# A decoder layer on one core: the order of work at four stage ends of a hand-scheduled kernel

## The chip, the cores and the metric

The kernel runs on one core of a Trainium2 chip. The metric is the device time of one execution in microseconds (us). A core has TensorE (PE, matmuls and transposes), VectorE (DVE), ScalarE (ACT), GpSimd (POOL) and SyncE (SP, which issues the DMAs here). Each engine runs its own list of instructions in order; they meet at semaphores.

## The reference

Four sequences of 1024 tokens by 256 features go through three pre-norm blocks, in float32.

```python
x = x + _L0_attn_ref(_layernorm(x), wq, wk, wv, wo)            # 16 heads of 16, distance attention
x = x + _L0_xattn_ref(_layernorm(x), ctx_768, Wq, Wk, Wv, Wo, bo)  # 77 context rows, 16 heads
x = x + _L0_ffn_ref(_layernorm(x), Wr, br, W1, b1, W2, b2)      # top-1 of 8 experts
...
attn = softmax(-arccosh(1 + 2 * |q - k|^2 / ((1 - |q|^2)(1 - |k|^2))))
...
top1 = argmax(x.mean(axis=1) @ Wr + br)        # one expert for a whole sequence
out = relu(x @ W1[top1] + b1[top1]) @ W2[top1] + b2[top1]
```

The expert of a sequence depends on the mean of the third LayerNorm over all its tokens, so its weights can only be fetched once the last token is normalised.

## The kernel before

The code is written by hand: each engine has one function that issues its instructions in program order, and `after(engine, name, n, b)` makes the engine wait until semaphore `name` has been raised n times within sequence b. Nothing else orders the work. A sequence is one `batch(b)` on each engine, and consists of these stages.

- **The quads** (L480 to L488 on ACT, L804 to L811 on DVE, L363 on POOL, L1173 to L1187 on PE): 64 steps of self-attention of sequence b, and between them the two expert matmuls of sequence b-1 (L1123 the hidden layer, L1146 the output). Whether the keys and queries allow the quick form is decided by a flag that DVE computes (L657 to L663). Each engine loads it (`load_flag`, L231) and branches. On PE the quick form is the first body, `pe.If(fast == 1)`, and the general form stands behind it in `pe.Else()`, so that the quick form ends in a jump over the general one (L1296).
- **The cross-attention**: for each of T = 8 tiles of 128 tokens `x_scores` (PE, L1258), `x_shift` and `x_sum` (DVE, L865 to L881), `x_exp` (ACT, L554), `x_turn` (PE transposes, L1272), `p_out` (ACT copies of them, L548), `x_weigh` (PE, L1286) and `x_residual` (DVE, L888, with the tile's LayerNorm statistics, L604). Inside it lies the second LayerNorm of the later half of the tokens: its statistics end on DVE, ACT takes the root (`layer_norm_std(1)`, L432), and DVE normalises (L616). On ACT that root stands ahead of `p_out` of tile 0.
- **The exchange**, where sequence b ends its cross-attention and sequence b+1 begins: `front_transposes` (PE, L1059) and `front_transposed` (ACT, L441) turn the normalised next sequence, `front_qk` (PE, L1072) makes its queries and keys in four pairs of tiles, `front_squares` (ACT, L449) and `front_features` (DVE, L631 to L655) make the attention features of each pair. The PSUM bank of a pair is free when DVE has read it (`qk_out`). The third LayerNorm of sequence b runs between: statistics and root (L608, L432), L616, `transpose_x(1, p)` on PE (L1050), `xT_out` on ACT (L436), the sums over tokens on DVE (L929), the router matmul (L1369), and the choice of the expert (L932 to L934), after which SP fetches its weights (L303 to L307). Then come `front_v` (L1081), `front_turns` (L1087 and L1100 on PE, L461 on ACT) and `front_gmat` (L1110).
- **The tail**, after sequence 3: no next sequence lies beside the third LayerNorm, the router, the fetch of the weights, the hidden layer and the output matmuls.

The tiles of the third LayerNorm and of the next sequence share one buffer, `x_hat`, which lies where W1 goes later; so DVE normalises sequence b only when PE has turned all of sequence b+1.

## Time and profile before

| | us |
|---|---|
| median of 3 runs | 1563.38 (1560.63 to 1564.72) |
| the profiled execution | 1564.93 |
| its span, first to last instruction | 1563.1 |

| engine | busy, us | share of the span |
|---|---|---|
| PE, matmuls | 1425.0 | 91% |
| PE, weight loads beside them | 724.1 | 46% |
| DVE | 1010.6 | 65% |
| ACT | 879.6 | 56% |
| POOL | 639.3 | 41% |

The mean granted clock of PE is 0.973 of full speed. In the profiled execution the quads of sequence 0 run from about 114 to 286 us, its cross-attention to 386, the exchange to 439; the next two sequences take 365 us each; the tail begins at about 1480 us. Times below are us from the start of the span. A timeline row reads: start, length, engine, line, operation, what it writes and reads, how many, and in brackets the engine's idle time just before it and what ended that. A float32 matmul leaves two records, a transpose one. "issue" is idle time in which the engine waited for nothing that the profile shows; PEldq and SPq are sequencers, which run ahead of their engines.

### The profile page before, as it was taken

The numbers are of one execution on the slowest core, as the hardware profiler recorded it, in microseconds if no ns is written. First come the engines' busy times: TensorE is split into PE (matmuls) and PEld (weight loads), VectorE is DVE, ScalarE is ACT, GpSimd is POOL, SyncE is SP. The second block draws the span as 40 slices with busy tenths as digits, with TensorE's granted clock in tenths as the row PEclk, the third lists the DMA queues.
The fourth block names the chain that finished last, engine by engine and source line by source line (L and its number), as shares of the span: only waits on it lengthen the run. The fifth ranks groups of instructions, "written<-read, shape, count | busy, mean of one in ns | idle before, by whom it ended". The sixth has DMA issues, their size and how long they took to land.

```text
span 1563.1 us, 19984 instructions
## 1 busy us (share of the span) xinstructions
PE 1425.0 (91%) x7824; PEld 724.1 (46%) x7824; DVE 1010.6 (65%) x1540; ACT 879.6 (56%) x928; POOL 639.3 (41%) x334
## 2 busy tenths in 40 slices
PE   7898998799899999989899999989899999979978
PEld 5562222477542333467552233367662233347736
DVE  2248999667457788667647778657637778756521
ACT  4448999423458777623257877732337877743210
POOL 1008889200048768310027768610007767711010
PEclk9998999899999999999999999999999999999989
DMA  5720000000300000100110000010030000000010
GB/s 163 253 92 1 1 1 1 2 0 1 123 1 1 1 1 15 43 0 1 58 66 1 1 1 14 1 42 1 8 115 1 0 1 14 1 16 0 1 57 27
DMA packets 37362, 44.10 MB, mean 28 GB/s; under 512 B 5549, under 2 KB 34561, under 8 KB 37249
## 3 DMA queue, kind: packets, MB, share of 16 engines
q1 hardware_dynamic: 37249, 42.60, 8.5%
q8 instruction: 70, 1.15, 0.3%
q14 instruction: 43, 0.35, 0.1%
HBM read 28.31 MB, written 14.29 MB: 27 GB/s over the span
## 4 chain that ended last, share of the span: by engine, by line
PE 72%; ACT 9%; issue 7%; DVE 6%; POOL 4%; DMA 1%; SPq 0%; ACTq 0%; POOLq 0%; DVEq 0%
PE PS L1173 13%; PE PS L1286 10%; PE PS L1187 9%; PE PS L1258 9%; PE PS L1123 7%; PE PS L1146 7%; ACT arena_t L480 4%; PE PS L1072 4%; POOL arena_t L363 3%; PE PS L1183 2%; PE PS L1110 2%; PE PS L1200 2%; PE PS L1081 2%; PE PS L1272 2%; PE PS L1100 2%
## 5 line engine op out<-in xcount | busy, mean ns | idle before, releaser
L363 POOL TENSOR_TENSOR arena_t<-arena_t 128x1024 f32<-128x1024 f32 x256 | 550.4, 2153 | 386.9 <-DVE arena_t L806 384.2
L488 ACT ACTIVATE arena_t<-arena_t 128x2048 f32<-128x2048 f32 x256 | 488.5, 1912 | 4.1 <-POOL arena_t L363 2.3
L806 DVE TENSOR_SCALAR arena_t<-PS 128x1024 f32<-128x1024 f32 x256 | 311.0, 1215 | 22.1 <-PE PS L1173 22.1
L1173 PE MATMUL PS<-kq 18*128 18x512 f32 x2048 | 293.8, 643 | 27.6 <-ACT arena_t L480 13.4
L1187 PE MATMUL PS<-arena_t,v_aug 128*32 128x512 f32 x2048 | 272.8, 606 | 2.9 <-ACT arena_t L488 2.8
L480 ACT ACTIVATE arena_t<-PS 128x512 f32<-128x512 f32 (+1 forms) x256 | 180.1, 703 | 168.2 <-PE PS L1173 168.2
L804 DVE TENSOR_SCALAR arena_t<-PS 128x512 f32<-128x512 f32 x192 | 131.3, 684 | 122.5 <-PE PS L1173 121.8
L1173 PEld LDWEIGHTS PS<-kq 18*128 18x128 f32 x2048 | 81.1, 183 | 212.1 <-ACT arena_t L480 153.3
L1286 PE MATMUL PS<-arena_m,arena_a 128*128 128x256 f32 (+1 forms) x640 | 153.0, 398 | 4.2 <-ACT arena_a L548 4.2
L1258 PE MATMUL PS<-arena_m,xT 128*128 128x308 f32 x512 | 142.2, 431 | 13.7 <-issue 7.8
L548 ACT ACTIVATE arena_a<-PS 128x512 f32<-128x512 f32 (+1 forms) x96 | 46.9, 523 | 173.0 <-PE PS L1272 171.9
L811 DVE TENSOR_TENSOR arena_t<-arena_t 128x512 f32<-128x512 f32 x192 | 141.8, 739 | 0.0
L1286 PEld LDWEIGHTS PS<-arena_m,arena_a 128*128 128x128 f32 (+1 forms) x640 | 126.2, 201 | 24.7 <-issue 3.9
L1187 PEld LDWEIGHTS PS<-arena_t,v_aug 128*32 128x32 f32 x2048 | 40.7, 108 | 194.0 <-issue 163.0
L339 POOL MEMSET arena_a<- 128x3328 f32 (+1 forms) x8 | 14.7, 1834 | 283.1 <-PE PS L1286 219.9
L1123 PE MATMUL PS<-xT,arena_w 128*128 128x512 f32 x256 | 124.8, 620 | 3.3 <-ACT b_sb L466 2.6
L1146 PE MATMUL PS<-arena_w,arena_a 128*128 128x256 f32 x512 | 125.2, 390 | 0.9 <-DVE arena_a L675 0.9
L1258 PEld LDWEIGHTS PS<-arena_m,xT 128*128 128x128 f32 x512 | 98.3, 194 | 50.8 <-issue 19.5
L1146 PEld LDWEIGHTS PS<-arena_w,arena_a 128*128 128x128 f32 x512 | 92.7, 189 | 57.4 <-issue 47.0
L865 DVE TENSOR_REDUCE pmax<-PS 128x16 f32<-128x1232 f32 x32 | 46.1, 1441 | 90.7 <-PE PS L1258 90.4
L1123 PEld LDWEIGHTS PS<-xT,arena_w 128*128 128x128 f32 x256 | 45.3, 192 | 80.9 <-issue 69.1
L1072 PE MATMUL PS<-wqkvT,arena_t 128*128 128x512 f32 x128 | 66.3, 673 | 16.7 <-DVE arena_a L644 13.5
(108 smaller groups left out, 1272.6 us busy)
## 6 DMA issues: line engine op xcount, KB each, us to landing
arena_w<-in_L_ffn_W_dram SPq DMA_DIRECT2D x8, 1024.0 KB, 8.3
m_cols_dram<-kq SPq DMA_DIRECT2D x8, 616.0 KB, 6.6
n_rows_dram<-kq SPq DMA_DIRECT2D x16, 308.0 KB
arena_m<-m_cols_dram SPq DMA_DIRECT2D x4, 1232.0 KB, 5.5
arena_m<-n_rows_dram SPq DMA_DIRECT2D x4, 1152.0 KB, 8.3
x<-in_x_dram SPq DMA_DIRECT2D x4, 1024.0 KB, 6.8
out_dram<-x SPq DMA_DIRECT2D x8, 512.0 KB, 3.1
arena_a<-in_L_xattn_Wq_dram SPq DMA_DIRECT2D x1, 1024.0 KB, 10.7
```

The lines of the kernel that those rows point to most:

```text
L363: pool.tensor_tensor(zt, zt, zt, ALU.mult).then_inc(sem["z_sq_pair"], 1)
L480: act.activation(root[:, q % NBUF, 0:n * QW], PS[:, 0:n, :].rearrange("p j q -> p (j q)"), ACT.Square, bias=1.0).then_inc(sem["squared"], 1)
L488: act.activation(root[:, q % NBUF, :], root[:, q % NBUF, :], ACT.Sqrt, bias=-1.0).then_inc(sem["rooted"], 1)
L804: dve.tensor_scalar(z_second, PS[:, 1, :], 0.0, 1.0, ALU.max, ALU.add).then_inc(sem["z_second"], 1)
L806: dve.tensor_scalar(root[:, q % NBUF, 2 * QW:4 * QW], PS[:, pair_bank(q):pair_bank(q) + 2, :].rearrange("p j q -> p (j q)"), 0.0, 1.0, ALU ...
L811: dve.tensor_tensor(z_second, z_second, z_second, ALU.mult).then_inc(sem["z_sq_second"], 1)
L1123: mm = pe.matmul(bank, W1_sb[:, c, ft * P:(ft + 1) * P], xT[:, c, half * 512:(half + 1) * 512], start=(c == 0), stop=(c == CT - 1))
L1146: last = pe.matmul(place, hT[:, f, t * P:(t + 1) * P], W2_sb[:, f, :], start=(f == 0), stop=(f == FT - 1))
L1173: mm = pe.matmul(PS[:, bank, :], kT[j * S:j * S + NF, g, kt * P:(kt + 1) * P], qT[j * S:j * S + NF, g, qh * QW:(qh + 1) * QW], start=True, ...
L1187: mm = pe.matmul(acc[j * S:(j + 1) * S, :], v_aug[:, kt, 4 * g + j, :], root[:, q % NBUF, j * QW:(j + 1) * QW], start=False, stop=(kt == T ...
L1258: last = pe.matmul(PS[:, i, 0:4 * NK], xT[:, c, t * P:(t + 1) * P], Mb[:, c, 4 * i * NK:4 * (i + 1) * NK], start=(c == 0), stop=(c == CT - 1))
L1286: last = pe.matmul(PS[:, 6 + t % 2, 0:C], pT[0:n, t % 2, k, :], Nb[0:n, k, :], start=(k == 0), stop=(k == PT - 1))
```

## The change

Seven edits, all of them of order or place; the arithmetic stays.

1. In the cross-attention ACT takes the second LayerNorm's second root ahead of `p_out` of tile 1, not of tile 0, and DVE does `x_sum(1)` ahead of the normalising that needs it.
2. The third LayerNorm is made in two parts, tiles 0 to 5 and tiles 6 and 7, each with its own statistics wait, root and reciprocal, into a buffer of its own, `x_hat3`, which lies where W2 goes later.
3. In the exchange PE makes the first pair's queries and keys once the first of the four copies is there (other PSUM banks, `front_tr_place`), and runs pairs 1 and 2 ahead of the router matmul. DVE makes the features of pair 0 ahead of the token sums, and those of pair 1 ahead of the choice of the expert.
4. `front_gmat` leaves the exchange: groups 0 and 1 stand ahead of the branch, groups 2 and 3 in both bodies. On PE the bodies change places, so that the quick form is the second one and a jump over the general form now stands at its start. PE's wait for the flag ahead of the second turn goes (another PSUM bank).
5. SP fetches b1 first, then W1 in two loads, the first 256 columns (W1_FIRST = 2 tiles) and the other 768; PE waits for them apart.
6. In the tail the transposes of tiles 0 to 5 stand ahead of `x_weigh(7)`, and the output matmuls of a tile begin when its own hidden parts are there.
7. The last store is cut: tiles 4 to 6, and tile 7 alone.

```diff
 ACT
                 x_exp(0)
-                layer_norm_std(1, slice(TH, T), b)
                 for t in range(1, T + 1):
-                    if t == T and b + 1 < B:
-                        front_std(b + 1)
+                    if t == 2:
+                        layer_norm_std(1, slice(TH, T), b)
+                    if t == T:
+                        if b + 1 < B:
+                            front_std(b + 1)
+                        layer_norm_std(2, LN3_TILES[0], b)
...
 DVE
                 norm_aggregate("stats", 0, TH, T)
+                x_sum(1)
                 norm_scale("std", 1, 0, TH, T, b)
                 for t in range(TH, T):
                     norm_tile(xb, "xhat", 0, t)
-                x_sum(1)
...
+                def norm_third(i):
+                    tiles = LN3_TILES[i]
+                    norm_scale("std", 2 + i, 0, tiles.start, tiles.stop, b)
+                    for t in range(tiles.start, tiles.stop):
+                        norm_tile(xb, "xhat", 0, t, x_hat3)
+
+                def sum_third(i):
+                    tiles = LN3_TILES[i]
+                    after(dve, "xt", TH + tiles.stop // 2, b)
+                    dve.tensor_reduce(xsum[:, i, :], xT[:, :, tiles.start * P:tiles.stop * P], AX, ALU.add
+                                      ).then_inc(sem["xs"], 1)
...
-                norm_scale("std", 2, 0, 0, T, b)
+                norm_aggregate("stats", 0, EARLY, T)
+                norm_third(1)
                 if b + 1 < B:
-                    after(dve, "f_tr", TH, b + 1)
-                else:
-                    after(dve, "tr", TH, b)
-                for t in range(T):
-                    norm_tile(xb, "xhat", 0, t)
-                for half in range(2):
-                    after(dve, "xt", TH + 2 * (half + 1), b)
...
+                    front_features(b + 1, range(1))
+                for i in range(2):
+                    sum_third(i)
+                if b + 1 < B:
+                    front_features(b + 1, range(1, 2))
                 after(dve, "rsc", 1, b)
...
                 if b + 1 < B:
-                    front_features(b + 1)
+                    front_features(b + 1, range(2, TH))
+                    front_flag(b + 1)
                     front_gm(b + 1)
 PE
-                    elif p == 0:
-                        after(pe, "f_xt", TH, b)
+                    else:
+                        after(pe, "f_xt", 1 if p == 0 else TH, b)
...
-                    if n == 1:
-                        after(pe, "flag", 1, b)
...
+                front_gmat(b, range(2))
                 fast = load_flag(pe, b)
-                with pe.If(fast == 1):
...
+                with pe.If(fast == 0):
+                    front_gmat(b, range(2, G))
...
+                with pe.Else():
+                    front_gmat(b, range(2, G))
+                    for q in range(QUADS + LAG):
...
-                x_weigh(T - 1)
-                after(pe, "pt_out", 3 * T, b)
                 if b + 1 < B:
+                    x_weigh(T - 1)
                     front_transposes(b + 1)
                     front_qk(b + 1, range(1))
-
-                for p in range(TH):
-                    transpose_x(1, p, b)
-                if b + 1 < B:
-                    front_qk(b + 1, range(1, 2))
+                    for p in range(TH):
+                        transpose_x(1, p, b)
+                    front_qk(b + 1, range(1, 3))
+                else:
+                    for p in range(TH - 1):
+                        transpose_x(1, p, b)
+                    x_weigh(T - 1)
+                    transpose_x(1, TH - 1, b)
...
-            hidden_done(B - 1)
+            after(pe, "w2_in", PER["w2_in"], B - 1)
             for t in range(T):
...
+                if t == TH:
+                    after(pe, "h_dve", FT, B - 1)
                 for part in range(4):
+                    if t == 0:
+                        after(pe, "h_act", 2 * part + 2, B - 1)
 SP
-                sp.dma_start(W1_sb, W1[bass.ds(e, 1)].rearrange("a (c p) f -> p (a c) f", p=P)).then_inc(sem["w1_in"], 16)
-                sp.dma_start(b1_rows[:, :], b1[bass.ds(e, 1)].rearrange("a (f p) -> (a f) p", p=P)).then_inc(sem["w1_in"], 16)
+                sp.dma_start(b1_rows[:, :], b1[bass.ds(e, 1)].rearrange("a (f p) -> (a f) p", p=P)).then_inc(sem["b1_in"], 16)
+                first = W1_FIRST * P
+                sp.dma_start(W1_sb[:, :, 0:first], W1[bass.ds(e, 1), :, 0:first]
+                             .rearrange("a (c p) f -> p (a c) f", p=P)).then_inc(sem["w1_first_in"], 16)
+                sp.dma_start(W1_sb[:, :, first:FF], W1[bass.ds(e, 1), :, first:FF]
+                             .rearrange("a (c p) f -> p (a c) f", p=P)).then_inc(sem["w1_in"], 16)
...
-            store_out(B - 1)
-            sp.wait_ge(stored, 32 * B)
+            store_out(B - 1, (0, TH, T - 1, T))
+            sp.wait_ge(stored, 32 * B + 16)
```

**ACT at the start of the cross-attention.** L432 is the root, L548 the copies `p_out`, L554 the exponential, L436 `xT_out`; in the changed kernel these are L445, L562, L568 and L449. Before:

```order
L554 ACT_TABLE_LOAD
L554 ACTIVATE arena_t<-arena_t 128x1232 [waits s_shifted]
L432 ACT_TABLE_LOAD
L432 ACTIVATE std<-meanvar 128x4 [waits s_stats]
L548 ACTIVATE arena_a<-PS 128x512 [waits s_ptr] x2
L548 ACTIVATE arena_a<-PS 128x256 [waits s_ptr]
L554 ACT_TABLE_LOAD
L554 ACTIVATE arena_t<-arena_t 128x1232 [waits s_shifted]
```

and now:

```order
L568 ACT_TABLE_LOAD
L568 ACTIVATE arena_t<-arena_t 128x1232 [waits s_shifted]
L562 ACTIVATE arena_a<-PS 128x512 [waits s_ptr] x2
L562 ACTIVATE arena_a<-PS 128x256 [waits s_ptr]
L568 ACTIVATE arena_t<-arena_t 128x1232 [waits s_shifted]
L445 ACT_TABLE_LOAD
L445 ACTIVATE std<-meanvar 128x4 [waits s_stats]
L562 ACTIVATE arena_a<-PS 128x512 [waits s_ptr] x2
L562 ACTIVATE arena_a<-PS 128x256 [waits s_ptr]
L449 ACTIVATE xT<-PS 128x2x256 [waits s_tr] x2
L568 ACT_TABLE_LOAD
```

The root has gone behind the copies of tile 0 and the exponential of tile 1; the number of table loads stays three.

**PE in the exchange and at the branch.** Before:

```order
L1286 MATMUL PS<-arena_m,arena_a 128x256 x10
L1059 MATMUL PS<-ident,arena_w 128x128 x16
L1072 MATMUL PS<-wqkvT,arena_t 128x512 x4
L1050 MATMUL PS<-ident,arena_w 128x128 x16
L1072 MATMUL PS<-wqkvT,arena_t 128x512 x4
L1369 MATMUL PS<-Wr_sb,xsum 1x8 x4
L1072 MATMUL PS<-wqkvT,arena_t 128x512 x8
L1081 MATMUL PS<-wqkvT,arena_t 128x256 x16
L1087 MATMUL PS<-ident,norm_low 1x128
L1100 MATMUL PS<-ident,arena_a 128x128 x64
L1110 MATMUL PS<-v_aug,arena_a 128x128 x32
L231 TENSOR_LOAD fast_flag
```

and now (L1110 is `front_qk`, L1088 `transpose_x`, L1412 the router, L1146 `front_gmat`):

```order
L1110 MATMUL PS<-wqkvT,arena_t 128x512 x4
L1088 MATMUL PS<-ident,arena_w 128x128 x16
L1110 MATMUL PS<-wqkvT,arena_t 128x512 x8
L1412 MATMUL PS<-Wr_sb,xsum 1x8 x4
L1110 MATMUL PS<-wqkvT,arena_t 128x512 x4
L1119 MATMUL PS<-wqkvT,arena_t 128x256 x16
L1125 MATMUL PS<-ident,norm_low 1x128
L1136 MATMUL PS<-ident,arena_a 128x128 x64
L1146 MATMUL PS<-v_aug,arena_a 128x128 x16
L241 TENSOR_LOAD fast_flag
L241 ISA x2
L1335 COMPARE_AND_BRANCH
```

Two pairs stand ahead of the router, one behind it, and half of the `front_gmat` matmuls have gone behind the branch.

**DVE in the exchange**, from the normalising of the third LayerNorm. Before:

```order
L616 TENSOR_SCALAR arena_w<-x,meanvar,rstd 128x256 x8
L929 TENSOR_REDUCE xsum<-xT 128x2 x2
L932 SCALAR_TENSOR_TENSOR route_s<-PS,br_sb 1x8
L933 MAX route_m<-route_s 1x8
L934 MAX_INDEX route_i<-route_m,route_s 1x8
L631 TENSOR_REDUCE norms<-arena_m 128x64
L636 TENSOR_SCALAR scale<-norms 128x2x16 x2
L641 RECIPROCAL scale<-scale 128x64
L644 TENSOR_TENSOR arena_a<-PS,scale 128x8x4x16 x2
```

and now:

```order
L636 TENSOR_SCALAR arena_w<-x,meanvar,rstd 128x256 x2
L651 TENSOR_REDUCE norms<-arena_m 128x64
L656 TENSOR_SCALAR scale<-norms 128x2x16 x2
L661 RECIPROCAL scale<-scale 128x64
L664 TENSOR_TENSOR arena_a<-PS,scale 128x8x4x16 x2
L941 TENSOR_REDUCE xsum<-xT 128x2 x2
L651 TENSOR_REDUCE norms<-arena_m 128x64
L656 TENSOR_SCALAR scale<-norms 128x2x16 x2
L661 RECIPROCAL scale<-scale 128x64
L664 TENSOR_TENSOR arena_a<-PS,scale 128x8x4x16 x2
```

The features of pair 0 have gone ahead of the sums, and those of pair 1 behind them, ahead of the choice of the expert.

## Rows read from the trace of the kernel before

**Rows 1.** The page: the chain that ended last by engine, and PE's instruction queue.
```profile
q8 instruction: 70, 1.15, 0.3%
...
PE 72%; ACT 9%; issue 7%; DVE 6%; POOL 4%; DMA 1%; SPq 0%; ACTq 0%; POOLq 0%; DVEq 0%
```

**Rows 2.** Stretches: length, busy PE, PEld, DVE, ACT, POOL (count), granted clock, DMA share, GB/s.
```profile
307.00:313.50 6.50, 5.14 (x13) 3.84 (x14) 3.53 (x9) 4.07 (x6) 4.52 (x1) 0.50 0.00 0
...
403.00:409.00 6.00, 5.66 (x7) 2.53 (x8) 3.87 (x11) 0.00 (x0) 0.00 (x0) 0.50 0.93 299
```

**Rows 3.** Timeline of PE in the cross-attention of sequence 0.
```profile
302.17 1.09 PE L1272 MATMUL PS<-ident,arena_t 128*128 128x128 f32 x8
307.80 0.69 PE L1272 MATMUL PS<-ident,arena_t 128*128 128x128 f32 x2 [4.53 <-ACT arena_a L548]
309.05 6.73 PE L1286 MATMUL PS<-arena_m,arena_a 128*128 128x256 f32 x20 [0.56 <-ACT arena_a L548]
...
322.89 4.49 PE L1286 MATMUL PS<-arena_m,arena_a 128*128 128x256 f32 x20
```

**Rows 4.** Timeline of ACT in the same stretch.
```profile
307.05 0.21 ACT L432 ACTIVATE std<-meanvar 128x4 f32<-128x4 f32 x1 [6.87 <-DVE meanvar L608]
```

**Rows 5.** Timeline of PE in the first exchange.
```profile
389.06 3.70 PE L1072 MATMUL PS<-wqkvT,arena_t 128*128 128x512 f32 x8 [0.84 <-ACT arena_t L441]
...
394.37 1.15 PE L1050 MATMUL PS<-ident,arena_w 128*128 128x128 f32 x8 [0.73 <-ACT xT L436]
...
403.34 9.93 PE L1072 MATMUL PS<-wqkvT,arena_t 128*128 128x512 f32 x16 [4.12 <-DVE arena_a L644]
```

**Rows 6.** Timeline of DVE in the first exchange.
```profile
394.83 2.56 DVE L929 TENSOR_REDUCE xsum<-xT 128x2 f32<-128x1024 f32 x2 [2.49 <-ACT xT L436]
...
399.80 1.19 DVE L631 TENSOR_REDUCE norms<-arena_m 128x64 f32<-128x1024 f32 x1
```

**Rows 7.** The chain in order of time, in the exchange and in the tail.
```profile
392.80 1.02 ACT arena_m L449
...
1496.02 4.32 DMA b_rows<-in_L_ffn_b_dram
```

**Rows 8.** Sequencers by line, ns min/median/max: PE's branch, POOL's, PE's flag load.
```profile
L1296 PEldq COMPARE_BRANCH  x8: 75/1670/3590, 112.3 to 1381.5; - x8
...
L359 POOLq COMPARE_BRANCH  x8: 34/38/40, 96.2 to 1376.2; - x8
...
L231 PEldq TENSOR_LOAD <-fast_flag x1: 318/318/318, 436.9 to 436.9; - x1
```

**Rows 9.** Timeline of PE at a branch, and where the quads end (sequences 0, 1, 3).
```profile
431.67 7.38 PE L1110 MATMUL PS<-v_aug,arena_a 128*128 128x128 f32 x64 [0.78 <-ACT kq L461]
...
288.59 6.08 PE L1258 MATMUL PS<-arena_m,xT 128*128 128x308 f32 x16 [2.57 <-issue]
...
654.89 4.38 PE L1258 MATMUL PS<-arena_m,xT 128*128 128x308 f32 x16 [1.06 <-issue]
...
1385.34 1.27 PE L1258 MATMUL PS<-arena_m,xT 128*128 128x308 f32 x4 [1.27 <-issue]
1388.59 5.07 PE L1258 MATMUL PS<-arena_m,xT 128*128 128x308 f32 x12 [1.98 <-issue]
```

**Rows 10.** Timeline of PE: the first queries and keys of sequence 0, and the tail.
```profile
72.35 7.13 PE L1072 MATMUL PS<-wqkvT,arena_t 128*128 128x512 f32 x16 [0.71 <-ACT arena_t L441]
...
1493.51 0.34 PE L1369 MATMUL PS<-Wr_sb,xsum 128*1 128x8 f32 x8 [1.94 <-DVE xsum L929]
...
1500.99 29.56 PE L1123 MATMUL PS<-xT,arena_w 128*128 128x512 f32 x64 [0.27 <-ACT b_sb L466]
1531.49 27.86 PE L1146 MATMUL PS<-arena_w,arena_a 128*128 128x256 f32 x128 [0.94 <-DVE arena_a L675]
```

**Rows 11.** Stretches in the tail: the fetch of the last W1, and the last store.
```profile
1496.50:1500.00 3.50, 0.00 (x0) 0.00 (x0) 0.00 (x0) 0.00 (x0) 0.00 (x0) 0.50 0.87 311
...
1560.90:1562.40 1.50, 0.00 (x0) 0.00 (x0) 0.00 (x0) 0.00 (x0) 0.00 (x0) 1.00 0.96 340
```

More of the change, by code:

```diff
@@ L624, in front_stats, with front_features @@
                         step(ins)
-            def front_features(b):
-                for p in range(TH):
+            def front_features(b, pairs):
+                for p in pairs:
                     tiles = slice(2 * p, 2 * p + 2)
@@ L960, in _ @@
                     heads += 1
[L961 removed]
+            front_features(0, range(TH))
+            front_flag(0)
             front_gm(0)
```

113 lines of the change are left out of this document (62 added, 51 removed).

## The prediction

> **What bounds the kernel now.** Read the page's chain first: TensorE (PE) holds 72% of it, "issue" 7%, ACT 9% [rows 1]. PE is the bound, so what can be won are the places where it stands still or runs at its lower clock. The list of who waited for whom and PE's timeline show four such places per sequence. Third, ask for the granted clock in stretches: it is 0.50, the lower of its two levels, in 307 to 313.5 us and in 403 to 409 us, both right behind a long idle time [rows 2]. So each of these waits is paid twice.
>
> - Cross-attention, once per sequence: PE stands 4.53 us for ACT's copies, then runs `x_weigh(0)` in 6.73 us where the next one takes 4.49 [rows 3]. ACT was not busy: it had stood 6.87 us in the root of the second LayerNorm, which waits for DVE's statistics, with the copies queued behind it [rows 4].
> - Exchange, three times: 0.84 us ahead of the first pair, 0.73 us inside the transposes, 4.12 us ahead of the third pair, whose two pairs then take 9.93 us where one takes 3.5 [rows 5]. DVE holds PSUM: it does the token sums and the routing before any features [rows 6].
> - The end of the quads: the jump over the general form. The branch takes 75 ns when it is not taken and up to 3590 ns when it is [rows 8]; PE is left idle 2.57 and 1.06 us in sequences 0 and 1, about 1 in 2, and 1.27 + 1.98 in 3 [rows 9].
> - The tail: nothing but the chain.
>
> **The change, part by part**, against the profiled execution's own 1564.93 us.
>
> *Second root (edit 1).* The statistics are there at 307.05 [rows 4]. PE's transposes of tile 0 begin at 302.17 [rows 3], so without the root ahead of them ACT's three copies begin some 0.6 us later and `x_weigh(0)` some 2.2 us after 302.17, at 304.35 instead of 309.05: 4.7 us. With no long stand the clock should not fall, so `x_weigh(0)` takes 4.4 instead of 6.73: 2.4 us. What comes late next? `x_exp(1)` follows at 306.5, DVE's `x_sum(1)` ends by 310.2, and PE needs it at 312.9, after `x_weigh(0)` and `x_scores(2)`. The root moves into the shade of those; POOL's 4.5 us addition of bo [rows 2] starts 3 us later than before by the shifted clock, and its result is wanted some 11 us after that. So 7.1 us, four times: **28.4**. Bounds: 4.7 each if the clock falls all the same (18.8), and 7.3 if the last 0.2 us go too (29).
>
> *Exchange (edits 2 and 3).* I follow one. Pair 0 starts when the transposes end, at 388.25 (0.8 earlier), and ends at 391.95. DVE had normalised six tiles before, in the wait for `x_weigh(7)`, and the last two by 390.1; so PE's 16 transposes run through, 1.85 us, to 393.8. Pairs 1 and 2 take 3.5 each, to 400.7, and the router 0.3, to 401.0. Meanwhile: square of pair 0 1.02 us [rows 7], from 391.95 to 393.0; features of a pair from L631 to the end of L644 3.4 us (399.80 to PE's restart less its issue, [rows 5, 6]), to 396.4; the sums 2.5 [rows 6], to 398.9; features of pair 1, to 402.3. Pair 3 may start then: PE stands 1.3 instead of 4.12 us, pairs 0 to 2 are done, and pair 3 ends at 405.75. Before, it ended at 403.34 + 9.93 = 413.27 [rows 5]. That is 7.5 us, and it contains 2.9 of the lower clock. What follows keeps its lengths: the values, then the 16 turns, which are paced by ACT's copies. The flag's wait costs nothing, as the first copy covers it. The expert is chosen some 3.5 us later; its weights are first needed 35 us on, and the extra DMA costs SP 0.5 us that nobody waits for. Three times: **22.5**. Bounds: 1.5 (0.8 + 0.7) each if DVE's chain keeps the stand as long as before, 8.8 if the stand of 1.3 went as well.
>
> *Branch (edit 4).* At the quads' end the jump goes. PE wins 2.57 us in sequence 0, plus 1.7 of the lower clock (6.08 against 4.38, [rows 9]), about 1.06 in 1 and in 2, and 1.27 + 1.98 + 1.96 (5.07 + 1.27 against 4.38) in sequence 3: 11.6. A jump to the instruction behind it remains there; POOL's jump over its short general form takes 0.04 us [rows 8], and I take that: nothing.
> At the quads' start the jump comes in. PE's sequencer loads the flag at 436.9 while the array works until 431.67 + 7.38 = 439.05, so it runs 2.15 us ahead [rows 8, 9]. From the load to the branch 0.7 us, the jump 3.4, the first matmul 0.25: 4.35 less 2.15 leaves 2.2 us idle between groups 1 and 2, four times 8.8. One of four jumps before was followed by a second stand of 1.98 us [rows 9] and two of four by the lower clock; I add 1.2 for all that: 10.0. Net **1.6** won. Bounds: with the jump hidden 11.6; with all four as dear as the worst one (2.2 + 2.0 + 2.0) a loss of 13.2.
> The rows say what a jump costs by how far it goes. The Trainium skill's "Runtime: NRT & Kernel Launch", Instruction fetch mechanics, says that a taken branch to a target outside the two loaded pages waits for a DMA that fetches the page: by it the long jump stalls and the one to the next instruction doesn't, as in my sum. But the Trainium skill's "Advanced Engine Details and Errata", Control Flow Timing, gives about 51 ns for a plain branch and 108 for a compare-and-branch; by that alone the new jump is free and the time 1493.4. The trace's taken jumps of over 3 us speak against it.
>
> *Start of sequence 0.* Pair 0 starts when the transposes end, before the last copies: 0.71 us of stand and the overlap of the last transposes with the copies [rows 10], **1.1**; bounds 0.7 and 1.2.
>
> *Tail (edits 2, 5, 6, 7).* `x_weigh(7)` starts 0.95 later, behind six tiles' transposes. Behind it only tiles 6 and 7 are left: statistics, root, reciprocal, two normalisings, four transposes, one copy; DVE's sum of six tiles runs while they are turned and copied, then 0.65 for the last two. The router starts at 1491.4 instead of 1493.51 [rows 10]: 2.1. Then b1 waited 4.32 us behind 1 MB of W1 [rows 7], which moves at 311 GB/s, in 3.4 us [rows 11]; now a quarter of W1 gates the first matmul, 2.4 won. The other three quarters have 6.9 us (16 of 64 records) to arrive in. The 0.94 ahead of the output matmuls [rows 10] goes, since tile 0 needs ACT's half alone: 0.9. The last store moves a quarter of the 1.5 us burst [rows 11]: 1.0. Sum **6.4**; bounds 3.5 (the small load no faster, the store as slow) and 7.5.
>
> Sum: 28.4 + 22.5 + 1.6 + 1.1 + 6.4 = 60.0, hence 1504.9 on the profiled execution's scale. The median of the runs stands 1.55 below it: **1503.4 us**, 3.8% faster.
>
> **The rivals.**
> - *The end jump is fetched too.* If any taken jump empties PE's prefetched instructions, the 11.6 at the quads' end stay and the new 10 come on top: 1515.0. For it: no PE jump in this trace is short. Against: POOL's 0.04 us. Chance 0.11.
> - *The clock falls in the shorter stands as well.* 1.3 us in the exchange and about 0.8 in the cross-attention, in pieces, remain. If they suffice, 4 x 2.4 + 3 x 2.9 = 18.3 are not won: 1521.7. For it: 1.98 us sufficed once in sequence 3. Against: 1.06 us at sequence 1's end did not [rows 9]. Chance 0.08; one of the two places alone, 1512 or 1513, 0.08 more.
> - *The new jump is hidden*, by the matmuls in PE's queue: 1493.4. Chance 0.05.
> - *Slower: PE's instructions arrive late through the whole quads.* The jump lands at the start of the longest straight piece of code. The queue that brings PE's instructions made 70 transfers [rows 1], some 44 of them in the quads. If the new landing leaves the prefetch no lead, each costs a stand like the 1.98 us one; from 31 of them on the kernel is slower, with all 44 at 1503.4 + 87 = 1590. Against: after each of the four old jumps the lead was back within one such stand. Chance 0.02.
> - *It doesn't do what it says.* The three pieces of the order show that it does; only a lost overlap that I can't see would give 1563. Chance 0.01.
>
> **How the numbers follow.** My forecast has 0.65, between 1497 and 1510. The range reaches to the end-jump case and beyond the single clock cases: 1497 to 1517, leaving out the hidden jump, both clocks and the slow case. A measurement of this kernel can tell 0.3% (4.7 us) from no change; every case but the last two lies far below. Faster 0.97, same 0.01, slower 0.02.
>
> **What would show each step.** In the changed profile: PE's stand behind tile 0's first transposes under 1 us and `x_weigh(0)` near 4.4; pair 3 of the exchange starting about 1.3 us behind the router matmul at a granted clock near 1; a stand of about 2.2 us in the middle of L1146's matmuls, and none ahead of the first `x_scores`; PE's taken branch over 3 us at the start, under 0.1 at the end; the hidden layer of the tail starting 5 us (not 7.5) behind the router. The prediction is wrong if the copies of tile 0 still wait, if ACT or DVE takes PE's place in the chain around 305 to 313, or if the clock's low stretches stay where they were.

## The result

The changed kernel takes **1507.92 us** (median of 4 runs, 1506.3 to 1508.51); the kernel before, timed beside it, 1564.05 (1560.63 to 1574.0). The ratio is 0.9629 with a 95% interval of 0.9585 to 0.9674, so 3.7% faster. The prediction was 1503.4, its range 1497 to 1517. The profiled execution took 1506.3, its span 1504.5: 58.6 us less than the span before, where the prediction's terms give 60.0. The profiled execution is the fastest of its four runs. One run of root_alone below, 1676.63 us at a mean granted clock of 0.838, is left out of its median and range.

The page of the changed kernel: PE's share of the span has risen to 93%, all other engines do the same work as before.

```profile
span 1504.5 us, 20004 instructions
...
PE 1396.3 (93%) x7824; PEld 713.6 (47%) x7824; DVE 1009.2 (67%) x1544; ACT 878.3 (58%) x932; POOL 639.7 (43%) x334
...
q8 instruction: 69, 1.13, 0.3%
...
PE 71%; ACT 9%; issue 7%; DVE 6%; POOL 4%; DMA 2%; SPq 0%; ACTq 0%; DVEq 0%; POOLq 0%
```

PE's busy time fell by 28.7 us though it runs the same matmuls. An estimate from the spans and mean clocks says that nearly all of it is clock: 1563.1 us at 0.973 lose 42 us, 1504.5 at 0.990 lose 15. Stretches of the changed kernel (columns as in [rows 2]): where [rows 2] shows 0.50 the clock is now 1.00 (390 to 396 holds the work that lay in 403 to 409 before). What is left at 0.50 lies at the start of sequence 0, at one new branch, early in the quads of sequence 0 and in the tail.

```profile
66.30:73.10 6.80, 4.67 (x18) 4.15 (x19) 0.10 (x1) 4.21 (x8) 3.67 (x2) 0.50 0.72 225
307.00:313.50 6.50, 5.78 (x29) 4.12 (x28) 4.73 (x8) 1.47 (x3) 3.81 (x1) 1.00 0.00 0
390.00:396.00 6.00, 4.63 (x19) 1.95 (x18) 5.76 (x18) 1.02 (x1) 0.00 (x0) 1.00 0.01 2
421.30:424.70 3.40, 3.33 (x16) 3.36 (x17) 0.00 (x0) 0.00 (x0) 0.00 (x0) 0.50 0.02 5
```

**Cross-attention.** PE's timeline, answering to [rows 3]: the 4.53 us stand is 0.25, and `x_weigh(0)` takes 4.56 us instead of 6.73.

```profile
300.22 1.09 PE L1310 MATMUL PS<-ident,arena_t 128*128 128x128 f32 x8
301.56 0.44 PE L1310 MATMUL PS<-ident,arena_t 128*128 128x128 f32 x2 [0.25 <-ACT arena_a L562]
302.56 4.56 PE L1324 MATMUL PS<-arena_m,arena_a 128*128 128x256 f32 x20 [0.56 <-ACT arena_a L562]
306.96 4.31 PE L1296 MATMUL PS<-arena_m,xT 128*128 128x308 f32 x16
```

ACT's timeline, answering to [rows 4]: the copies come first, and the root waits for nothing but its own table load, in the shade of PE's `x_weigh(0)`.

```profile
300.91 1.51 ACT L562 ACTIVATE arena_a<-PS 128x512 f32<-128x512 f32 x3 [3.98 <-PE PS L1310]
303.25 1.23 ACT L568 ACTIVATE arena_t<-arena_t 128x1232 f32<-128x1232 f32 x1 [0.83 <-DVE arena_t L892]
304.50 1.28 ACT L445 ACT_TABLE_LOAD   x1
305.80 0.20 ACT L445 ACTIVATE std<-meanvar 128x4 f32<-128x4 f32 x1
```

**Exchange.** PE's timeline, answering to [rows 5]. The pairs run without a stand up to the router matmul; one stand of 1.37 us is left ahead of the last pair, for DVE's features.

```profile
377.65 1.91 PE L1097 MATMUL PS<-ident,arena_w 128*128 128x128 f32 x16
379.40 3.60 PE L1110 MATMUL PS<-wqkvT,arena_t 128*128 128x512 f32 x8
382.84 1.91 PE L1088 MATMUL PS<-ident,arena_w 128*128 128x128 f32 x16
384.58 7.03 PE L1110 MATMUL PS<-wqkvT,arena_t 128*128 128x512 f32 x16
391.55 0.34 PE L1412 MATMUL PS<-Wr_sb,xsum 128*1 128x8 f32 x8
393.26 3.67 PE L1110 MATMUL PS<-wqkvT,arena_t 128*128 128x512 f32 x8 [1.37 <-DVE arena_a L664]
```

**Branch.** PE's timeline in sequences 0 and 1, where groups 0 and 1 of `front_gmat` end and groups 2 and 3 begin, and at the end of the first quads, where [rows 9] had a stand of 2.57 us and now none is.

```profile
112.22 3.81 PE L1146 MATMUL PS<-v_aug,arena_a 128*128 128x128 f32 x32 [2.34 <-issue]
...
288.25 4.42 PE L1296 MATMUL PS<-arena_m,xT 128*128 128x308 f32 x16
...
415.13 3.81 PE L1146 MATMUL PS<-v_aug,arena_a 128*128 128x128 f32 x32 [0.78 <-ACT kq L475]
421.37 5.38 PE L1146 MATMUL PS<-v_aug,arena_a 128*128 128x128 f32 x32 [2.43 <-issue]
```

The branch itself, min/median/max in ns. Only four are recorded, not eight: at the quads' end no branch is recorded at all, so whether a jump to the next instruction is still carried out there can't be seen.

```profile
L1335 PEldq COMPARE_BRANCH  x4: 3420/3608/3800, 108.6 to 1122.2; - x4
```

**Start of sequence 0.** The timeline answers to [rows 10]. The 0.71 us of stand is gone, but transposes and pairs lie in a low-clock stretch of 6.8 us (66.3 to 73.1); before it was 3.4 us (67.7 to 71.1).

```profile
68.43 3.65 PE L1097 MATMUL PS<-ident,arena_w 128*128 128x128 f32 x16 [4.04 <-issue]
71.87 7.64 PE L1110 MATMUL PS<-wqkvT,arena_t 128*128 128x512 f32 x16
```

**Tail.** PE's timeline, and the piece of the chain with the first load of W1.

```profile
1436.39 0.76 PE L1088 MATMUL PS<-ident,arena_w 128*128 128x128 f32 x4 [2.15 <-DVE arena_w L636]
1438.96 0.35 PE L1412 MATMUL PS<-Wr_sb,xsum 128*1 128x8 f32 x8 [1.81 <-DVE xsum L941]
1442.39 0.24 PE L1154 MATMUL PS<-ident,b_rows 8*128 8x8 f32 x1 [3.09 <-DMA b_rows<-in_L_ffn_b_dram]
1444.27 29.89 PE L1161 MATMUL PS<-xT,arena_w 128*128 128x512 f32 x64 [1.63 <-DMA arena_w<-in_L_ffn_W_dram]
1473.99 27.79 PE L1184 MATMUL PS<-arena_w,arena_a 128*128 128x256 f32 x128
```

```profile
1441.45 2.68 DMA arena_w<-in_L_ffn_W_dram
```

b1 is no longer last; the small load of W1 is. From the router matmul to the hidden layer it is 5.31 us instead of 7.49 [rows 10].

To see where the time went I cut both profiles at the first matmul of each stage on PE. In the table, us over the stages named:

| term | stages, before and after | won | predicted |
|---|---|---|---|
| second root, 4 times, from tile 0's transposes to `x_scores(2)` | 13.44, 13.75, 13.88, 13.49; now 6.74 or 6.75 | 27.6 | 28.4 |
| exchange, 3 times, from its first transposes to `front_gmat` | 45.36, 45.52, 45.59; now 37.47 | 24.0 | 22.5 |
| quads' ends | quads and first `x_scores` of all sequences: 875.8, now 863.9 | 12.0 | 11.6 |
| quads' starts | `front_gmat` 7.38 each; now 9.96, 11.62, 10.09, 9.70 | -11.9 | -10.0 |
| start of sequence 0 | 106.17, now 106.07 | 0.1 | 1.1 |
| tail | | 6.8 | 6.4 |
| sum | | 58.6 | 60.0 |

### The profile page after: what moved, and what is told of

Same layout as the page of the kernel before. It is cut to its first block, busy times and chain, and to the rows that moved or that the text cites. A ratio compares the mean times of both kernels' runs of the same rounds, so it can differ in the third digit from the quotient of the medians.

```text
span 1504.5 us, 20004 instructions
## 1 busy us (share of the span) xinstructions
PE 1396.3 (93%) x7824; PEld 713.6 (47%) x7824; DVE 1009.2 (67%) x1544; ACT 878.3 (58%) x932; POOL 639.7 (43%) x334
## 3 DMA queue, kind: packets, MB, share of 16 engines
q1 hardware_dynamic: 38353, 42.60, 8.7%
## 4 chain that ended last, share of the span: by engine, by line
PE 71%; ACT 9%; issue 7%; DVE 6%; POOL 4%; DMA 2%; SPq 0%; ACTq 0%; DVEq 0%; POOLq 0%
PE PS L1211 13%; PE PS L1225 10%; PE PS L1324 9%; PE PS L1296 9%; PE PS L1161 8%; PE PS L1184 7%; ACT arena_t L494 4%; POOL arena_t L376 3%; PE PS L1110 2%; PE PS L1146 2%; PE PS L1221 2%; PE PS L1119 2%; PE PS L1310 2%; PE PS L1238 2%; ACT kq L475 1%
## 5 line engine op out<-in xcount | busy, mean ns | idle before, releaser
L1324 PE MATMUL PS<-arena_m,arena_a 128*128 128x256 f32 (+1 forms) x640 | 143.4, 380 | 3.7 <-ACT arena_a L562 3.7
L1296 PE MATMUL PS<-arena_m,xT 128*128 128x308 f32 x512 | 138.4, 423 | 5.9 <-DVE arena_t L892 5.9
L562 ACT ACTIVATE arena_a<-PS 128x512 f32<-128x512 f32 (+1 forms) x96 | 47.0, 524 | 162.2 <-PE PS L1310 160.9
L1324 PEld LDWEIGHTS PS<-arena_m,arena_a 128*128 128x128 f32 (+1 forms) x640 | 119.4, 190 | 20.5 <-issue 3.2
L1161 PEld LDWEIGHTS PS<-xT,arena_w 128*128 128x128 f32 x256 | 45.4, 192 | 82.5 <-issue 71.1
L568 ACT ACTIVATE arena_t<-arena_t 128x1232 f32<-128x1232 f32 x32 | 39.4, 1231 | 54.4 <-DVE arena_t L892 54.4
## 6 DMA issues: line engine op xcount, KB each, us to landing
arena_m<-n_rows_dram SPq DMA_DIRECT2D x4, 1152.0 KB, 11.6
```

What stands on the lines that cost most here:

```text
L1161: mm = pe.matmul(bank, W1_sb[:, c, ft * P:(ft + 1) * P], xT[:, c, half * 512:(half + 1) * 512], start=(c == 0), stop=(c == CT - 1))
L1296: last = pe.matmul(PS[:, i, 0:4 * NK], xT[:, c, t * P:(t + 1) * P], Mb[:, c, 4 * i * NK:4 * (i + 1) * NK], start=(c == 0), stop=(c == CT - 1))
L1324: last = pe.matmul(PS[:, 6 + t % 2, 0:C], pT[0:n, t % 2, k, :], Nb[0:n, k, :], start=(k == 0), stop=(k == PT - 1))
```

## The experiments

The kernel before took 1563.3 to 1565.5 us (medians) in these sessions. Stage lengths are from one profile of each kernel, cut as above.

**changed_again.** The changed kernel once more, no edit.

> The changed kernel as it is, beside the others on the same chip. Expected 0.963 of the kernel before, near 1506 to 1508 us. It also asks why the first pair of sequence 0 brought 0.1 us and not 1.1. Theory A: PE's granted clock was low for longer there (66.3 to 73.1 us instead of 67.7 to 71.1), which depends on where the low stretch happens to lie in an execution; then another profile shows another length and up to 1 us difference before front_gmat of sequence 0. Theory B: something in the order holds it; then front_gmat of sequence 0 starts at 106.1 us again.

Measured: 1509.66 us (1506.87 to 1513.18), ratio 0.9655 (0.9636 to 0.9675). Exchanges 37.47, tail within 0.4 us stage by stage, but the start 107.34 us (low clock from 67.3 to 74.1) and `front_gmat` 12.02, 11.23, 9.71 and 9.60. So the exchanges and the cross-attention repeat to 0.01 us, while the start and the branches move by 1 to 2 us from one execution to the next, with the clock.

**root_alone.** The kernel before with edit 1 only.

```diff
                 x_exp(0)
-                layer_norm_std(1, slice(TH, T), b)
                 for t in range(1, T + 1):
+                    if t == 2:
+                        layer_norm_std(1, slice(TH, T), b)
...
+                x_sum(1)
                 norm_scale("std", 1, 0, TH, T, b)
...
-                x_sum(1)
```

> The kernel before with edit 1 alone (ACT's second root behind x_exp(1), DVE's x_sum(1) ahead of the normalising). Theory: the copies of tile 0 were held by the root, and the low clock came from that stand; four times 6.7 to 7.1 us, 27 to 28 us in all, 0.982 of the kernel before, with PE's stand behind tile 0's transposes near 0.9 us and x_weigh(0) in 4.5 us at granted clock 1. Rival: the low clock has another cause; then 4 x 4.6 = 18 us, 0.988, and x_weigh(0) stays at 6.6 us. Rival: the gain needs the other edits; then under 10 us.

Measured: 1540.3 us (1538.57 to 1541.84), ratio 0.9841 (0.9821 to 0.986). The four stages are 6.74 us each: 27.6 us won, the whole term, with nothing else of the change present. The span fell by 4.5 us less than that: the start, which edit 1 does not touch, took 4.4 us more than before (110.53 us, low clock from 68.4 to 78.7), and the small differences of the other stages cancel but for 0.1.

**routing_first.** Of edit 3, the order of pairs and features is undone: the sums and the choice of the expert ahead of any features, one pair ahead of the router.

```diff
-                if b + 1 < B:
-                    front_features(b + 1, range(1))
                 for i in range(2):
                     sum_third(i)
-                if b + 1 < B:
-                    front_features(b + 1, range(1, 2))
...
-                    front_qk(b + 1, range(1, 3))
+                    front_qk(b + 1, range(1, 2))
```

> The changed kernel with edit 3's order undone: DVE sums, router and choice of the expert ahead of all features, and the router matmul ahead of pair 2 on PE. Theory: pair 0's features end 5 us later, PE stands some 4.0 us behind the router matmul, the clock falls again, and pairs 2 and 3 take 9.9 us; each exchange 43.7 us instead of 37.5 (before 45.4), 18.6 us in all, 0.975 of the kernel before. Rival: the gain of the exchange comes from the third LayerNorm's early part and buffer; then the exchange stays at 39 us or less.

Measured: 1519.6 us (1519.46 to 1521.37), ratio 0.9701 (0.9676 to 0.9727). Exchanges 42.48, 41.91 and 42.60. PE's timeline shows the old stand of 4.12 us, to the hundredth, back ahead of the last pairs:

```profile
389.62 0.34 PE L1408 MATMUL PS<-Wr_sb,xsum 128*1 128x8 f32 x8
394.08 9.37 PE L1106 MATMUL PS<-wqkvT,arena_t 128*128 128x512 f32 x16 [4.12 <-DVE arena_a L664]
```

and the stretch 391.8 to 398.6 at the lower clock:

```profile
391.80:398.60 6.80, 4.52 (x6) 1.95 (x7) 5.74 (x15) 0.00 (x0) 0.00 (x0) 0.50 0.67 208
```

That is less than the 43.7 us expected. The order is thus worth 4.4 to 5.1 us of an exchange's 8.0. The other 2.9 to 3.6 stay with the order undone. In the first exchange they are 2.1 ahead of the router (its end lies 8.9 us behind that of the first transposes, 11.0 before: pair 0 starts earlier, the second transposes don't wait) and 0.6 in the last two pairs (9.37 us for 9.93 [rows 5]).

**third_norm_late.** Of edit 2, the timing is undone: both parts of the third LayerNorm behind the last residual; they keep their own buffer. In the tail the transposes of edit 6 go back behind `x_weigh(7)` with it.

```diff
-                    norm_third(0)
...
                 norm_aggregate("stats", 0, EARLY, T)
+                norm_third(0)
                 norm_third(1)
...
-                    for p in range(TH - 1):
-                        transpose_x(1, p, b)
                     x_weigh(T - 1)
-                    transpose_x(1, TH - 1, b)
+                    for p in range(TH):
+                        transpose_x(1, p, b)
```

> The changed kernel with the third LayerNorm's first part normalised only together with its second (tiles 0 to 7 behind the last residual), and in the tail the transposes of tiles 0 to 5 behind x_weigh(7) again. Theory: in the exchange PE is still in the first pair until 392, so the early part is worth nothing there (37.5 to 37.7 us each), and in the tail it is worth 2.5 us between x_weigh(6) and the router: 1 to 4 us slower than the changed kernel, 0.964 to 0.967 of the one before. Rival: it carries the exchange; then 41 us or more each and 10 us slower in all.

Measured: 1510.37 us (1506.77 to 1511.63), ratio 0.9635 (0.9607 to 0.9663). Exchanges 37.47 us, unchanged; the last cross-attention up to the router 77.77 instead of 76.15. The early part is worth nothing in the exchange, where PE has other work. In the tail it and the earlier transposes are worth 1.6 us together, not the 2.5 expected.

**one_w1_load.** Edit 5 undone: W1 whole, ahead of b1.

```diff
-                sp.dma_start(b1_rows[:, :], ...)
-                sp.dma_start(W1_sb[:, :, 0:first], ...)
-                sp.dma_start(W1_sb[:, :, first:FF], ...)
+                sp.dma_start(W1_sb, ...)
+                sp.dma_start(b1_rows[:, :], ...)
```

> The changed kernel with edit 5 undone: W1 in one load, ahead of b1. Theory: from the router matmul to the first hidden matmul of the tail 7.4 to 7.5 us as before, not 5.3: 2.2 us. Nothing changes in the three exchanges, where W1 is wanted 30 us later. Rival: the extra DMA and its 1 KB runs cost something in the exchanges; then those get shorter here.

Measured in a single run: 1510.13 us; from the router to the hidden layer 7.92 us instead of 5.31, exchanges 37.47 or 37.48. PE's timeline has the wait for b1 back:

```profile
1447.21 0.24 PE L1150 MATMUL PS<-ident,b_rows 8*128 8x8 f32 x1 [7.06 <-DMA b_rows<-in_L_ffn_b_dram]
```

**branch_as_before.** Edit 4's branch undone: all of `front_gmat` ahead of it, the quick form first, the long jump at its end.

```diff
-                front_gmat(b, range(2))
+                front_gmat(b, range(G))
                 fast = load_flag(pe, b)
-                with pe.If(fast == 0):
+                with pe.If(fast == 1):
...
```

> The changed kernel with edit 4's branch undone: all four groups of front_gmat ahead of the flag load, the quick form first, the jump at the quads' end. Theory from the two profiles: the edit gives 12.0 us at the quads' ends and takes 11.9 at their starts, so this kernel takes the same time as the changed one within 2 us (0.963), with front_gmat back at 7.4 us and PE's stands of 2.6, 1.1, 0.9 and 3.3 us back at the quads' ends. Rival: the stands at the ends were only in the path because of what followed them (low clock, late o_project); then this kernel is 5 us or more faster than the changed one. Rival, the edit was worth the 1.6 us that I predicted or more: slower by 2 to 5 us.

Measured: 1509.79 us (1506.7 to 1519.06), ratio 0.9665 (0.9626 to 0.9705), the same as the changed kernel. `front_gmat` is 7.38 four times, 11.9 us less than in the changed kernel, and quads with first `x_scores` take 14.6 us more, 2.6 more than the kernel before had there, with a low-clock stretch inside the last quads (1345.1 to 1351.9). Less these 2.6 us the long jump costs 12.0 at the ends, and 11.9 at the starts: the same, as far as these runs can tell. Their intervals leave a few us open either way, so the predicted 1.6 is not excluded by the times; the stages speak for 0.1.

**four_groups_ahead.** The changed kernel's bodies, but all of `front_gmat` ahead of the branch: 32 records more in front of the jump.

```diff
-                front_gmat(b, range(2))
+                front_gmat(b, range(G))
                 fast = load_flag(pe, b)
                 with pe.If(fast == 0):
-                    front_gmat(b, range(2, G))
```

> The changed kernel with all four groups of front_gmat ahead of the flag load and the jump, the quick form still second. Theory: the sequencer's lead is a count of records, 2.15 us of these short ones, however much work stands ahead; so the stand is 2.2 to 2.5 us again, now between front_gmat and the first scores, and the four stretches from the start of front_gmat to the first scores take 9.6 to 12 us each as in the changed kernel. Rival: work ahead of the jump hides it, twice as much hides all; then 7.4 us each and 10 us under the changed kernel.

Measured in a single run: 1521.14 us, the mean clock 0.978 for 0.990. PE's timeline in sequence 0: the stand has only moved to the first scores matmuls.

```profile
110.13 7.38 PE L1146 MATMUL PS<-v_aug,arena_a 128*128 128x128 f32 x64 [0.78 <-ACT kq L475]
120.06 1.14 PE L1211 MATMUL PS<-kq 18*128 18x512 f32 x8 [2.54 <-issue]
```

The granted clock was 0.50 from 121.8 to 152.6 us. The quads, with the stand, took 182.27, 216.67, 219.75 and 218.70 us instead of 172.22 and three times 214.63, 21.3 more in all.

```profile
121.80:152.60 30.80, 27.67 (x106) 5.73 (x106) 18.13 (x22) 17.58 (x16) 17.40 (x8) 0.50 0.00 1
```

More matmuls ahead of the branch did not cover the jump. From the start of `front_gmat` to the first scores behind the stand it is 9.93, 9.38, 9.57 and 9.75 us: 9.1 us above four times 7.38, where the changed kernel has 11.9. The other 12 of the 21.3 us lie behind that, at the lower clock: 7.4 in sequence 0, 2.9 and 1.6 in 2 and 3. One run can't tell whether this order brings the long low stretch; the next kernel has one as well, without a stand ahead of it.

**jump_covered.** The quick form first and all of `front_gmat` ahead of the branch, as before the change, and the first `x_scores` now inside both bodies, ahead of the jump at the end.

```diff
+                front_gmat(b, range(G))
+                with pe.If(fast == 1):
...
+                    quads_read()
+                    after(pe, "xt", 2, b)
+                    after(pe, "mn_in", 48, b)
+                    x_scores(0)
```

> The changed kernel with the quick form first again, but x_scores(0) moved into both forms, in front of the jump at the quads' end. Theory: PE's sequencer runs ahead by a count of records (16 of them between the flag load and the last matmul record of front_gmat, 0.115 us each, hence 2.15 us), so behind 16 records of x_scores (0.26 us each, 4.2 us) a jump of 3.4 us is hidden: front_gmat 7.4 us, no stand at the starts, less than 0.7 us at the ends, 11 to 12 us under the changed kernel, 1495 to 1497 us, 0.955 of the kernel before. Rival: the sequencer's lead is a time of about 2 us whatever the matmuls; then a stand of 1.3 to 1.7 us at each end, 5 to 7 us under the changed kernel. Rival: a second stand behind the jump (1.98 us in sequence 3 before) comes in some sequences all the same.

Measured: 1506.74 us (1505.8 to 1507.78), ratio 0.9635 (0.9619 to 0.9651), 2.9 us less than changed_again beside it and not the 11 to 12 that were expected. The stages say that the jump was hidden: `front_gmat` 7.38 us four times, quads 1 to 3 at 214.63, the first `x_scores` 11.99, 14.04, 12.14 and 11.81. PE's timeline and the branch in sequences 0 and 1:

```profile
293.37 4.41 PE L1296 MATMUL PS<-arena_m,xT 128*128 128x308 f32 x16
297.62 3.62 PE L1238 MATMUL PS<-woT,kq 128*128 128x256 f32 x16
...
642.27 4.31 PE L1296 MATMUL PS<-arena_m,xT 128*128 128x308 f32 x16
646.42 0.38 PE L1238 MATMUL PS<-woT,kq 128*128 128x256 f32 x1
648.93 3.40 PE L1238 MATMUL PS<-woT,kq 128*128 128x256 f32 x15 [2.13 <-issue]
```

```profile
L1335 PEldq COMPARE_BRANCH  x1: 3314/3314/3314, 293.4 to 293.4; - x1
...
L1335 PEldq COMPARE_BRANCH  x1: 3637/3637/3637, 641.9 to 641.9; - x1
```

In sequence 1 the jump, too, ends (641.9 + 3.6 = 645.5) before `x_scores` does (646.6). The 2.13 us are a second stand, one record further on, of the kind of the 1.98 us in sequence 3 of [rows 9]: the second rival came true beside the theory. But PE stayed at the lower clock from 118.8 to 146.1, and the quads of sequence 0 took 178.95 us.

```profile
118.80:146.10 27.30, 25.33 (x98) 4.96 (x98) 15.29 (x18) 16.88 (x14) 16.07 (x8) 0.50 0.00 1
```

**sum_early, covered_and_sum_early, mixed_branch.** Three kernels side by side on one chip. All have the tail's first token sum early; sum_early is otherwise the changed kernel, covered_and_sum_early has the branch of jump_covered, and mixed_branch has it for sequences 1 to 3 and the changed kernel's for sequence 0.

```diff
                     norm_third(0)
                     x_residual(T - 2)
+                    sum_third(0)
                 step(x_residual(T - 1))
...
-                for i in range(2):
+                for i in range(b + 1 == B, 2):
                     sum_third(i)
```

> The changed kernel with one more move: in the tail DVE makes the token sums of tiles 0 to 5 right behind the residual of tile 6, ahead of the residual of tile 7 and the statistics, not behind the last normalising. Theory: in the changed kernel's tail DVE's sums of six and of two tiles (2.27 us together) stand in the chain right ahead of the router; the first is 1.6 to 1.7 us of it, and its input is there early, so the stretch from the last x_scores group to the router goes from 76.15 to about 74.5 us and the whole time falls by some 1.6 us, to about 1506 to 1507 us. Rival: the sums move ahead of the residual of tile 7, so DVE comes to that one later and the whole chain behind it shifts by the same 1.6 us: 76.1, nothing gained. Second rival: the start of sequence 0 varies by up to 5 us between kernels with the place of its low-clock stretch (105.6 to 110.5 us in nine profiles), and hides the gain in the total; the stage's own length then shows it.

> The kernel jump_covered (quick form first, all of front_gmat ahead of the branch, the first x_scores inside both forms ahead of the jump at the end) with the early token sums of the tail. It is also the second look at the quads of sequence 0 in that order. Theory A (the order decides the clock there): in jump_covered PE stayed at the lower clock from 118.8 to 146.1 us where the changed kernel had it from 120.9 to 131.1; if that comes from the order of work it shows again, quads of sequence 0 about 179 us, and the total is 1505 (1506.7 less the tail's 1.6). Theory B (chance, from one execution to the next): the stretch is about 10 us, those quads 172 to 173, and the total about 1499 us. In both the front_gmat stages are 7.38 us, and quads 1 to 3 are 214.6.

> Sequence 0 branches as in the changed kernel (half of front_gmat ahead, a jump at the start), sequences 1 to 3 as in jump_covered (no jump at the start, the one at the end covered by the first x_scores); early token sums as well. If the jump at the start of sequence 0 is what keeps its low-clock stretch short, the quads of sequence 0 are 172.2 us as in the changed kernel and not 179, front_gmat is 9.96 once and 7.38 three times, quads 214.6. Against the changed kernel's 1508: less 9.3 us for the three jumps with their clock (11.62 + 10.09 + 9.70 less 3 x 7.38), plus 2.3 for stands and clock in three first x_scores stages and 4.4 for the three stages of 70.69 that jump_covered made 72.14, less 1.6 in the tail: about 1504. Rival: 72.14 does not come back, 1499.5. Rival: the low-clock stretch of sequence 0 is as long as in jump_covered (it is not the jump that decides), 1510.

Measured: sum_early 1507.57 us (1505.44 to 1510.37), ratio 0.9636 (0.9612 to 0.9661); **covered_and_sum_early 1500.59** (1497.75 to 1517.31, five of six under 1505.3), ratio 0.9613 (0.9574 to 0.9652); mixed_branch 1500.73 (1499.81 to 1503.18), ratio 0.959 (0.9567 to 0.9613).

The sums were worth 0.4 us (75.74 for 76.15), not the 1.6 of my theory, and the rival missed too. DVE's timeline of sum_early shows why: the residual is not late, but DVE now waits for ACT's copy, which the long sum had covered.

```profile
1436.70 0.42 DVE L910 TENSOR_TENSOR x<-PS,x 128x256 f32<-128x256 f32 x1 [1.83 <-PE PS L1325]
...
1440.23 0.69 DVE L941 TENSOR_REDUCE xsum<-xT 128x2 f32<-128x512 f32 x1 [1.16 <-ACT xT L449]
```

The covered jump is worth 7.0 us on this chip by the medians (1507.57 less 1500.59). One of its six runs took 1517.31, so the intervals of the two ratios overlap; mixed_branch, with 6.8 us, has no such run. The stages show where it comes from: 11.8 us less in the four `front_gmat`, 2.1 more in the first `x_scores` (a second stand of 1.99 us in sequence 1), and 2.9 more behind two stands of 1.48 us that the lower clock followed. In sequence 0 the quads took 172.22 us with a low-clock stretch of 10.2 us, as theory B had it, and the first `x_scores` follow the quads without a stand:

```profile
286.05 1.06 PE L1226 MATMUL PS<-arena_t,v_aug 128*32 128x512 f32 x8 [0.73 <-ACT arena_t L502]
287.04 4.41 PE L1297 MATMUL PS<-arena_m,xT 128*128 128x308 f32 x16
```

```profile
119.50:129.70 10.20, 8.23 (x30) 1.76 (x26) 7.28 (x9) 7.61 (x6) 7.80 (x5) 0.50 0.00 0
```

mixed_branch had 11.80, then 7.38 three times, for `front_gmat`, and came to the same time: 1500.73, not the 1504 expected.

**jump_covered_again.** jump_covered once more.

> jump_covered unchanged, in another session. It gave 1505.8 to 1507.8 us in all four of its runs, with a low-clock stretch of 27.3 us at the start of the quads of sequence 0 (178.95 us); the same kernel with the early token sums gave 1497.8 to 1505.2 in five of six, with a stretch of 10.2 us (172.22). The two differ by one DVE reduction 1300 us later. Theory A (the stretch comes with the session, the chip or the execution, not with the program): quads of sequence 0 at 172.2 us and a median of about 1501. Theory B (it belongs to this program): 179 us and 1506 to 1507 again. In both front_gmat is 7.38 us four times and quads 1 to 3 are 214.6.

Measured: 1501.87 us (1500.59 to 1516.49), ratio 0.9631 (0.9602 to 0.9661); quads of sequence 0 at 174.18 us, the stretch 115.7 to 129.3. So theory A, as far as one more profile goes: the program can run without the 27 us stretch. The two sessions were also on different chips, and what chose it in the first was not found. The second stand of sequence 1 is there again, 2.07 us.

## Why the prediction was nearly right, and where it was not

**Second root: 27.6 for 28.4.** The mechanism and both of its halves (the stand and the clock behind it) came as worked out, and root_alone shows the term by itself. `x_weigh(0)` starts 2.34 us behind the transposes where 2.2 was forecast, and takes 4.56 for 4.4.

**Exchange: 24.0 for 22.5.** The end of pair 3 lies 17.4 us behind the end of the transposes (379.56 to 396.93); the forecast said 17.5, with a stand of 1.3 that is 1.37. The first exchange won 7.9 us, the other two 8.1: they were 0.2 longer before than the one I followed, and the values and turns behind the pairs became 0.2 shorter. routing_first shows the cause for over half of it. Of edit 2 nothing can count here but the buffer of its own, as third_norm_late shows that its two parts give an exchange nothing. What the buffer gives, and what the early start of pair 0, was not measured apart.

**Branch: 0.1 for 1.6.** The quads' ends gave 12.0 for 11.6, and the end without the long jump costs nothing: no stand, no record. The step that failed is the price of the new jump. I took 2.2 us of stand each and 1.2 for all clock: the rows show stands of 2.34, 2.43, 2.47 and 2.08 us, and the stages 2.3 to 2.7 each with what PE loses around them (10.3 in all), and 1.6 of clock in sequence 1: 11.9 for 10.0. With that edit 4's branch is worth next to nothing, and branch_as_before agrees within its noise.
The rule I weighed was the Trainium skill's "Runtime: NRT & Kernel Launch", Instruction fetch mechanics: a taken branch to a target outside the loaded pages waits for a fetch. The trace agrees in that the long jump took 3.42 to 3.80 us; that this is a fetch is not shown, and of the jump to the next instruction there is no record to compare. The 108 ns for a compare-and-branch of the Trainium skill's "Advanced Engine Details and Errata", Control Flow Timing, do not hold for this one; the 75 ns of [rows 8], not taken, are near it.

**Start of sequence 0: 0.1 for 1.1.** The stand went as forecast; the step that failed is that the clock would stay as it was. The term itself comes out. From the first transposes to `front_gmat` it took 37.79 us before, of which 2.7 at 0.50, and 37.64 now, of which 4.7. In the twelve profiles with the changed code there it took 36.87 to 38.25 us, with 3.1 to 5.9 us at 0.50, about half a microsecond more for each one at the lower clock. With the 2.7 of before that gives 36.7 by estimate, 1.1 less. The whole stage took 104.9 to 110.5 us in fourteen profiles. The rest of that spread lies ahead of those transposes, which begin between 67.9 and 72.2 us; its cause is open.

**Tail: 6.8 for 6.4.** Up to the router 2.7 for 2.1, router to hidden layer 2.2 for 2.4 (the smaller load of W1 takes 2.68 us from issue to landing), hidden layer to output matmuls 0.8 for 0.9, the end 1.1 for 1.0. Of the first, third_norm_late gives the early third LayerNorm and transposes 1.6; the rest was not taken apart. The single run of one_w1_load gives edit 5 2.6, where 2.2 was expected; its low-clock stretch is 3.4 us longer there.

**The rivals.** There is no stand at 288.25, so nothing is paid at the quads' end. The clock does not fall behind the 1.37 us of the exchange or the short stands of tile 0, in any profile that has them; it does in some behind another short stand, which the forecast had not named (see the end). The new jump is not hidden, not even with 32 records more ahead of it. PE's instructions did not come late through the quads: 214.63 us with the jump at the start, 215.8 before. Of the 4.5 us between forecast and median the sum's excess is 1.4; the other 3.1 are the place of the profiled execution among its runs, 1.55 above the median before and 1.62 below it now.

## What to carry over

Look at the granted clock behind each long stand of PE and price the two together: taking a stand of 4.5 us away won 6.9 here, and of the 58.6 us won 28.7 are PE's busy time. A taken jump on PE past a long body costs about 3 us at whichever end it stands (11.9 and 12.0 for four), so moving it wins nothing; it is hidden when the matmuls queued right ahead of it are long ones (the 16 records of `x_scores`, 7 us less in all by the medians), not when they are many. And an operation that stands in the chain may hide a wait: the early token sum took 1.65 us out of it (2.34 for both sums, now 0.69), a wait of 1.16 came up in its place, and it won 0.4.

## What the runs showed that I had not expected

- **The lead of PE's sequencer behaves like a count of records, not a time.** The sequencer comes to the flag load while records that it has passed are still queued, and the traces show how many:

```profile
L241 PEldq TENSOR_LOAD <-fast_flag x1: 490/490/490, 107.7 to 107.7; - x1
...
L241 PEldq TENSOR_LOAD <-fast_flag x1: 492/492/492, 115.4 to 115.4; - x1
```

The first is the changed kernel, where the 32 records ahead of it end at 109.9: 2.2 us. The second is four_groups_ahead, where 64 records end at 117.5: 2.1 us. At 0.115 us a record (7.38 over 64) both are 18 or 19 records. In jump_covered the sequencer is at the jump at 293.4 and 641.9, and the records of `x_scores` end at 297.8 and 646.6: 4.4 and 4.7 us, at 0.27 a record (4.31 over 16) 16 or 17 records (only 16 stand between its last wait and the jump). So twice the work ahead left the stand as it was (2.34 and 2.54 us), and longer records hid a jump of up to 3.8 us.
- **A second stand can follow a jump that is hidden.** In sequence 1 of all three profiles with the branch of jump_covered it is 2.13, 1.99 and 2.07 us, one record behind `x_scores`; mixed_branch has 0.97 in sequence 2 instead. So it looks tied to the program and not to the execution. Its cause is open.
- **The same program meets the lower clock for different lengths.** jump_covered had 27.3 us of it early in the quads in one session, 13.6 in another, and 4.8 us of time hang on that; in four_groups_ahead, beside kernels with 10.2, it was 30.8. A stand of 1.48 us behind DVE, once per sequence in the cross-attention, was followed by a stretch at 0.50 in none of four sequences of the changed kernel and in two of jump_covered (72.14 us for that stage, not 70.69), and in 12 of 56 over the fourteen profiles. What decides it was not found. A comparison of a few us in this kernel needs both kernels in one session, and the stages' lengths beside the total.
